# Norm sums through TensorE as f16 high and low parts, key blocks placed by DMA, and a new table of ticks

## The chip, the core and the metric

One core of one Trainium2 chip runs the whole program. TensorE (PE) multiplies matrices and writes to PSUM banks, VectorE (DVE), ScalarE (ACT) and GpSimd (POOL) work element by element, SyncE (SP) issues DMAs. Each engine has its own queue of instructions, taken in order; semaphores order work between engines. The metric is the device time of one execution in microseconds (us): 1703.59 us before the change, the median of 3 runs (1702.45 to 1703.64).

## The reference

The input is x, 4 sequences of 1024 tokens with 256 features. Three blocks are added to it in turn, the first and the third with the same weights:

```
x = x + 0.5 * ffn(layernorm(x))
x = x + attn(layernorm(x))            # attn(y) = y + scan(...) @ w_out + b_out
x = x + 0.5 * ffn(layernorm(x))

ffn:   h = silu(x@w1.T * s1) * (x@w2.T * s2)     # ternary weights, 1024 hidden
       h = gelu(h@h1.T * s3); h = gelu(h@h2.T * s4); return h@w3.T * s5
layernorm:  m = mean(x); v = var(x); (x - m) / sqrt(v + 1e-5)
attn:  n = layernorm(x) * ln_g + ln_b            # its own norm
       q, k, v, beta = split(n @ w_qkvb + b); beta = sigmoid(beta); k = k / max(|k|, 1e-6)
       per head (16 heads of 16) and token t:    # a delta-rule scan over 1024 tokens
         S = S + outer(beta_t * (v_t - S k_t), k_t);  o_t = S q_t
```

## The kernel before

Features lie on the 128 partitions (256 features are two halves side by side), tokens on the free axis. The tokens are cut into 8 slabs of 512 columns (128 tokens of 4 sequences), and each slab into two half slabs of 256 columns, the 16 "parts" of the attention. In a part the scan goes in 4 chunks of 16 tokens. Feed-forward work comes in 20 "calls" of up to 448 columns, a call mixing columns of the first and the second feed-forward block. Its weights are fp8, its inputs f16 pairs: a value is split into a high f16 part and the rest as a low f16 part, and both go through the same matmul, one after the other, into the same bank.

**Frames and ticks.** A frame f is one call beside one attention part. It has 88 ticks, one for each feed-forward slot of TensorE (4 matmuls: slots 0 to 15 the first layer with its gate, 16 to 47 and 48 to 79 the two hidden layers, 80 to 87 the last). Every engine runs the same loop over frames and ticks (`in_order`) and emits at each tick first the norm's parts due there (`ln`), then the attention's (`attention`), then its share of the feed-forward slot some ticks back (`ffn`, lag 2 on ScalarE, 5 on GpSimd, 1 on VectorE). So the numbers in the tables (`E_RETR`, `E_STATE`, `E_QK`, `E_KK`, `LN_ATT`, `ffn_ln` and so on) are no times: they set the order on each engine's queue, and the semaphores do the rest.

**The norm.** Each part and each call has one norm, 36 in all. GpSimd adds the two feature halves of x into `feature_sum` (L579), TensorE multiplies it with the constant matrix `average` (L1103, float32), which gives the mean on all partitions; VectorE centres (L866), ScalarE squares (L687), GpSimd adds the squares' halves (L583), TensorE averages again (L1103), ScalarE takes the root (L693), VectorE the reciprocal (L875, in four quarters for a call) and the product (L884). For a call ScalarE then casts `xn_hi` (L701) and GpSimd subtracts for `xn_lo` (L586); the next call's first matmul waits for that (`ln_lo`).

**The scan.** For each chunk VectorE turns the keys into `KTr` (L975) and, after TensorE's `retrieve` (L1202), solves the chunk's updates in 8 steps (L998, L1000) and turns them into `Uz` (L1005). ScalarE copies the turned keys as 4 diagonal blocks of 32 partitions into `Kz` (`make_kz`, L767). TensorE's `update` (L1211) multiplies both onto the state; VectorE splits the state into f16 parts (L1012 to L1016) and ScalarE spreads these in 4 copies (L783) for the next `retrieve`. Rows of key and query products (`kk`, `qk`) are made by GpSimd (`pairs`, L629), split by ScalarE and GpSimd (L797, L637) except for the short key rows, and summed over a head by TensorE (L1188 to L1191).

**SyncE** loads weights and x at the start; later it only stores a finished slab and refills its buffer, each behind its waits.

Of the kernel before, what the change touches and what calls it, by code (L numbers as in the profile page):

```python
# [137 lines left out]

ATT_BANKS = 3
Q_, K_, V_, B_ = range(4)  # L140
E_RETR = [2, 22, 43, 66]
E_STATE = [16, 37, 58, 83]
E_PROJ = {K_: 41, Q_: 46, V_: 46, B_: 41}
E_NORM = 42
E_OUT = 49
E_QK = [0, 3, 7, 5, 21, 10, 21, 16, 22, 28, 31, 27, 31, 38, 39, 41]
KK_ROWS = [t for m in range(C // 2 - 1, -1, -1) for t in (2 * m, 2 * m + 1) if t]
E_KK = dict(zip(KK_ROWS, [57, 60, 60, 64, 64, 70, 74, 77, 75, 80, 84, 86, 87, 89, 84]))


PAIR_LEAD = {"whole": 1, "half": 22}
HIGH_LEAD, LOW_LEAD = 9, 6
ACT_LAG, POOL_LAG, DVE_LAG = 2, 5, 1
# [3 lines left out]
E_KQ_HIGH, E_K_LOW, E_Q_LOW = 59, 74, 71  # L157
E_O_LOW = 80
# [13 lines left out]
def ffn_ln(at):  # L172

    return dict(sum=at, mean=at + 4, center=at + 4, square=at + 4, sq_sum=at + 3, var=at + 9, root=at + 10, recip0=at + 10, recip1=at + 11, recip2=at + 11, recip3=at + 13, norm=at + 17, apply=at + 26, low=at + 24)


def half_ln(at):

    return dict(sum=at + 5, mean=at + 2, center=at + 3, square=at + 8, sq_sum=at + 5, var=at + 7, root=at + 9, recip0=at + 9, recip1=at + 9, recip2=at + 11, recip3=at + 12, norm=at + 13, apply=at + 13, low=at + 14)
# [3 lines left out]
LN_SECOND = dict(sum=20, mean=34, square=37, sq_sum=27, var=39, root=48, apply=60, low=69)  # L183
LN_FFN = 52
# [27 lines left out]
SAVE_LAG = 3  # L212
# [79 lines left out]
def build(nc, x, w, wqkvb, wout, par, out):  # L292
    with ExitStack() as ctx:
# [6 lines left out]
        def sem(name):  # L300
# [10 lines left out]
        average = sb("average", [P, P])  # L311
        head_ones = sb("head_ones", [P, P])
# [11 lines left out]
        feature_sum = roots[:, 1, :]  # L324
        xn_hi = sb("xn_hi", [P, KT_IN, N], F16)
# [43 lines left out]
            "ln_summed", "ln_squared", "ln_sq_summed", "ln_inverted", "ln_normed"))  # L369

# [130 lines left out]
        def _(sp):  # L501
# [23 lines left out]
            for s in range(SLABS - 1):  # L525
# [3 lines left out]
                if s + RING < SLABS:  # L529
                    sp.wait_ge(stored, (s + 1) * 16)  # L530
                    sp.wait_ge(x_loaded, 16 * (s + RING - 1))
                    sp.dma_start(X[:, s % RING, :, :], x[:, s + RING, :, :]).then_inc(x_loaded, 16)
# [8 lines left out]
        def _(pool):  # L541
            pool.memset(average[:, :], 1.0 / HID).then_inc(masks_ready, 1)
            pool.memset(eps[:, 0:1], LN_EPS).then_inc(eps_ready, 1)
# [126 lines left out]
        def _(act):  # L670
# [619 lines left out]
```

## Time and profile before

| | |
|---|---|
| runs, median (lowest, highest) | 1703.59 us (1702.45, 1703.64) |
| the profiled execution's own time | 1703.29 us |
| its span, first to last instruction | 1701.5 us |
| mean granted TensorE clock | 0.998 |
| busy: TensorE, VectorE, ScalarE, GpSimd | 97%, 74%, 74%, 75% |
| TensorE's weight loads | 60% |

The share of an engine is the time in which one of its instructions ran. A matmul's recorded time includes the drain of its pipeline, and the next one starts before it is over; what a matmul costs in a dense stretch is the distance between two starts. A float32 matmul is recorded as two instructions. In the rows below "idle before" is the time that the engine stood still before an instruction, with the instruction that released it; in a merged row of the timeline "x2" means two instructions in a row.

### The profile page before, as it was taken

To read this page: it belongs to the slowest core of one execution; us is meant where nothing else is said; L and a number is where in the kernel's file an instruction comes from. 1 tells how busy PE (TensorE), PEld (TensorE's weight loads), DVE (VectorE), ACT (ScalarE), POOL (GpSimd) and SP (SyncE) were. 2 spreads that over 40 slices of the span, in tenths; PEclk is the share of its full clock that TensorE was granted. 3 is DMA by queue.
4 is the path that set the end of the run, shared out by engine and by line. 5 is a ranking of instruction groups with operands and counts; after the bars stand their busy time and mean duration, and the time that the engine had idled before them with its cause. 6 is when DMAs were issued, how large, how long until landed. Compare 5 with 4: busy or idle time off the path is not lost.

```text
span 1701.5 us, 31307 instructions
## 1 busy us (share of the span) xinstructions
PE 1651.6 (97%) x10385; PEld 1016.2 (60%) x10385; DVE 1258.3 (74%) x3152; ACT 1251.0 (74%) x2510; POOL 1279.5 (75%) x1594
## 2 busy tenths in 40 slices
PE   6989999999999999999999999999999999999999
PEld 5765556565656555565656565555656565655578
DVE  5456787878788787878787887878787878878541
ACT  4668687777778686887777786867877777867654
POOL 4574887969686877869696868778696868687563
PEclk9999999999999999999999999999999999999999
DMA  7200000000000000000000000000000000000000
GB/s 279 75 1 1 1 2 1 2 1 1 1 26 1 1 1 1 26 1 2 1 26 1 2 1 1 1 1 26 1 1 1 2 1 14 1 3 12 13 2 13
DMA packets 5279, 23.26 MB, mean 14 GB/s; under 512 B 640, under 2 KB 1664, under 8 KB 3584
## 3 DMA queue, kind: packets, MB, share of 16 engines
q1 hardware_dynamic: 5120, 21.26, 3.4%
q8 instruction: 85, 1.39, 0.3%
q14 instruction: 74, 0.61, 0.1%
HBM read 17.06 MB, written 4.19 MB: 12 GB/s over the span
## 4 chain that ended last, share of the span: by engine, by line
PE 60%; DVE 12%; POOL 8%; ACT 6%; issue 5%; DVEq 0%; POOLq 0%; ACTq 0%
PE ffn_bank L1152 37%; PE att_bank L1173 6%; PE ffn_bank L1135 5%; PE state_bank L1211 3%; POOL hid_lo L600 3%; POOL pairs L629 2%; DVE terms L998 2%; PE att_bank L1188 2%; PE att_bank L1189 2%; PE att_bank L1220 2%; ACT state_parts L783 2%; PE att_bank L1103 2%; DVE state_bank L1000 2%; DVE roots L875 1%; POOL pairs_lo L637 1%
## 5 line engine op out<-in xcount | busy, mean ns | idle before, releaser
L1152 PE MATMUL ffn_bank<-hid_hi,w_sb 128*128 128x448 f16 (+1 forms) x2880 | 941.0, 337 | 7.6 <-ACT hid L732 3.8
L1152 PE MATMUL ffn_bank<-hid_lo,w_sb 128*128 128x448 f16 (+1 forms) x2880 | 940.9, 337 | 0.0
L600 POOL TENSOR_TENSOR hid_lo<-hid,hid_hi 128x448 f16<-128x448 f32 (+1 forms) x480 | 466.2, 989 | 180.8 <-ACT hid_hi L708 180.6
L1152 PEld LDWEIGHTS ffn_bank<-hid_hi,w_sb 128*128 128x128 fp8e4 x2880 | 285.6, 99 | 210.6 <-issue 10.8
L1152 PEld LDWEIGHTS ffn_bank<-hid_lo,w_sb 128*128 128x128 fp8e4 x2880 | 282.1, 98 | 209.2 <-issue 14.7
L629 POOL TENSOR_TENSOR pairs<-KQ 128x288 f32<-128x288 f32 (+15 forms) x496 | 319.9, 667 | 108.2 <-DVE KQ L925 105.5
L637 POOL TENSOR_TENSOR pairs_lo<-pairs,pairs_hi 128x448 f16<-128x448 f32 (+15 forms) x416 | 319.7, 784 | 31.5 <-ACT pairs_hi L797 31.5
L708 ACT CAST hid_hi<-hid 128x448 f16<-128x448 f32 (+1 forms) x480 | 240.1, 537 | 35.7 <-DVE hid L897 32.9
L732 ACT ACTIVATE hid<-ffn_bank,par_sb 128x448 f32<-128x448 f32 (+1 forms) x320 | 175.6, 600 | 110.9 <-PE ffn_bank L1152 103.9
L797 ACT CAST pairs_hi<-pairs 128x448 f16<-128x448 f32 (+15 forms) x416 | 168.6, 439 | 81.4 <-POOL pairs L629 76.2
L1135 PE MATMUL ffn_bank<-xn_hi,w_sb 128*128 128x448 f16 (+1 forms) x640 | 211.7, 340 | 16.2 <-DVE hid L897 9.0
L1135 PE MATMUL ffn_bank<-xn_lo,w_sb 128*128 128x448 f16 (+1 forms) x640 | 211.2, 339 | 0.0
L783 ACT COPY state_parts<-own_parts 32x512 f16<-32x512 f16 x256 | 157.2, 614 | 33.4 <-DVE own_parts L1016 28.7
L1000 DVE TENSOR_REDUCE state_bank<-terms 128x16 f32<-128x32 f32 (+7 forms) x512 | 159.4, 311 | 17.6
L962 DVE TENSOR_TENSOR qk_u<-att_bank,U_sb 128x32 f32<-128x32 f32 (+15 forms) x256 | 111.2, 434 | 68.1 <-PE att_bank L1189 68.1
L998 DVE TENSOR_TENSOR terms<-NK,state_bank 128x32 f32<-128x32 f32 (+7 forms) x512 | 152.5, 298 | 9.8
L964 DVE TENSOR_REDUCE O_in<-qk_u 128x32 f32<-128x32 f32 (+15 forms) x256 | 112.5, 439 | 8.8
L1173 PE MATMUL att_bank<-xn,wqkvb_sb 128*128 128x256 f32 x512 | 115.8, 379 | 0.9 <-ACT xn L698 0.9
L897 DVE SCALAR_TENSOR_TENSOR hid<-ffn_bank,par_sb,gate 128x448 f32<-128x448 f32 (+1 forms) x160 | 100.7, 638 | 19.6 <-ACT gate L719 15.3
L948 DVE TENSOR_TENSOR NK<-att_bank,beta 128x448 f32<-128x448 f32 (+14 forms) x240 | 96.9, 417 | 18.0 <-PE att_bank L1189 12.6
L875 DVE RECIPROCAL roots<-roots 128x112 f32<-128x112 f32 (+2 forms) x90 | 82.8, 970 | 37.0 <-ACT roots L693 37.0
L719 ACT ACTIVATE gate<-ffn_bank,par_sb 128x448 f32<-128x448 f32 (+1 forms) x160 | 96.7, 605 | 16.0 <-PE ffn_bank L1135 13.9
(95 smaller groups left out, 2220.7 us busy)
## 6 DMA issues: line engine op xcount, KB each, us to landing
NK<-in_w SPq DMA_DIRECT2D x11, 1024.0 KB, 5.9
X<-in_x SPq DMA_DIRECT2D x7, 512.0 KB, 3.7
out<-X SPq DMA_DIRECT2D x7, 512.0 KB, 2.6
wqkvb_sb<-in_wqkvb SPq DMA_DIRECT2D x1, 1024.0 KB, 8.5
X<-in_x SPq DMA_DIRECT2D x2, 256.0 KB, 6.5
out<-X SPq DMA_DIRECT2D x2, 256.0 KB, 2.1
wout_sb<-in_wout SPq DMA_DIRECT2D x1, 256.0 KB, 9.6
par_sb<-in_par SPq DMA_DIRECT2D x1, 24.0 KB, 2.5
```

The source lines that it names most:

```text
L600: pool.tensor_tensor(hid_lo[layer % 2][:, m, 0:call.width], hid[:, u % HID_BUFFERS, 0:call.width], hid_hi[layer % 2][:, m, 0:call.width], ...
L629: pool.tensor_tensor(packed(pair(pairs, q, dot), n), later, earlier, ALU.mult).then_inc(pairs_made if dot in SPLIT else pairs_ready, 1)
L637: pool.tensor_tensor(pair(pairs_lo, i, dot), pair(pairs, DOT[dot], dot), pair(pairs_hi, i, dot), ALU.subtract).then_inc(pairs_ready, 1)
L708: act.copy(hid_hi[layer % 2][:, m, 0:call.width], hid[:, u % HID_BUFFERS, 0:call.width]).then_inc(hid_hi_ready, 1)
L732: act.activation(hid[:, (u + i) % HID_BUFFERS, cols], ffn_ps(call, j), ACT.Gelu, scale=p(("h1_s", "h2_s")[layer - 1], m)).then_inc(ffn_rea ...
L783: act.copy(state_parts[rows, :, :, rows], own_parts[rows, :, :, :]).then_inc(state_ready, 1)
L797: act.copy(pair(pairs_hi, i, dot), pair(pairs, DOT[dot], dot)).then_inc(pairs_hi_ready, 1)
L998: nc.vector.tensor_tensor(part, rows, known.to_broadcast([P, 2, GB, n]), ALU.mult).then_inc(solve_step, 1)
L1000: nc.vector.tensor_reduce(u_view[:, :, 2 * m:n].rearrange("p g v -> p v g"), part, AX.X, ALU.add).then_inc(solve_step, 1)
L1135: mm = nc.tensor.matmul(ffn_ps(call, k), weight(name, kk, m), v[:, kk, cols], start=kk == 0 and part == 0, stop=kk == KT_IN - 1 and part == 1)
L1152: mm = nc.tensor.matmul(ffn_ps(call, j), weight(name, kk, 2 * pair + i), v[:, kk, cols], start=kk == 0 and part == 0, stop=kk == KT_FF - 1 ...
L1173: mm = nc.tensor.matmul(ps[:, g * HALF:(g + 1) * HALF], wqkvb_sb[:, k, j * P:(j + 1) * P], xn[:, k, cols], start=k == 0, stop=k == KT_IN - 1)
```

## The change

It has three parts.

1. In every norm but the first, ScalarE casts `feature_sum` to f16 (`sum_high`, `sq_high`), GpSimd subtracts that from the sum for the f16 rest (`sum_low`, `sq_low`), and TensorE multiplies both with `average16`, two f16 matmuls into one bank in place of the float32 one. The parts lie in `roots[:, 0, :]`.
2. `make_kz` moves from ScalarE to SyncE: 4 DMAs per chunk from `KTr` to `Kz`. SyncE now walks over frames and ticks as well, with the store at tick 3 and the refill at tick 10 of the frame after a slab's last call.
3. The tables of ticks and lags have new numbers.

```diff
-E_RETR = [2, 22, 43, 66]
-E_STATE = [16, 37, 58, 83]
+E_RETR = [1, 19, 42, 65]
+E_STATE = [13, 37, 52, 79]
...
-PAIR_LEAD = {"whole": 1, "half": 22}
-HIGH_LEAD, LOW_LEAD = 9, 6
-ACT_LAG, POOL_LAG, DVE_LAG = 2, 5, 1
+PAIR_LEAD = {"whole": 1, "half": 14}
+HIGH_LEAD, LOW_LEAD = 7, 4
+ACT_LAG, POOL_LAG, DVE_LAG = 3, 5, 1
...
-    return dict(sum=at, mean=at + 4, center=at + 4, square=at + 4, sq_sum=at + 3, var=at + 9, root=at + 10, recip0=at + 10, recip1=at + 11, recip2=at + 11, recip3=at + 13, norm=at + 17, apply=at + 26, low=at + 24)
+    return dict(sum=at, sum_high=at + 5, sum_low=at + 1, mean=at + 3, center=at + 4, square=at + 8, sq_sum=at + 7, sq_high=at + 8, sq_low=at + 9, var=at + 12, root=at + 9, recip0=at + 13, recip1=at + 13, recip2=at + 19, recip3=at + 19, norm=at + 22, apply=at + 23, low=at + 25)
...
-LN_ATT = dict(sum=14, mean=12, center=21, square=22, sq_sum=22, var=31, root=33, recip=33, norm=37, y_recip=41, apply=36, low=37)
+LN_ATT = dict(sum=1, sum_high=4, sum_low=3, mean=4, center=6, square=9, sq_sum=9, sq_high=11, sq_low=15, var=24, root=29, recip=31, norm=31, y_recip=37, apply=35, low=37)
-LN_FFN = 52
+LN_FFN = 61
...
+        average16 = sb("average16", [P, P], F16)
+        sum_parts = roots[:, 0, :].bitcast(F16).rearrange("p (a n) -> p a n", a=2)
...
+            def make_kz(w, c):                                       # SyncE
+                i = w * HCH + c
+                if i:
+                    sp.wait_ge(dstate_ready, i)
+                sp.wait_ge(k_turned, i + 1)
+                for q in range(QUADS):
+                    rows = slice(q * 32, (q + 1) * 32)
+                    sp.dma_start(Kz[rows, :, q * 32:(q + 1) * 32], KTr[rows, c % 2, :, :]).then_inc(kz_ready, 16)
...
+            for f in FRAMES:
+                for e in range(TICKS):
+                    for s in range(SLABS - 1):
+                        if f == call_of(2, s, HALVES - 1).n - 1 and e == E_STORE:
+                            store(s)
+                        if f == call_of(2, s, HALVES - 1).n - 1 and e == E_REFILL and s + RING < SLABS:
+                            refill(s)
+                    for c in range(HCH):
+                        if 0 <= f < PARTS and e == E_RETR[c] + 1:
+                            make_kz(f, c)
...
+                if part == "sum_low" and i:                          # GpSimd; sq_low alike
+                    pool.wait_ge(sum_hi_ready, i)
+                    pool.tensor_tensor(sum_parts[:, 1, 0:n], feature_sum[:, cols], sum_parts[:, 0, 0:n], ALU.subtract).then_inc(sum_lo_ready, 1)
...
+                if part == "sum_high" and i:                         # ScalarE; sq_high alike
+                    act.wait_ge(ln_summed, i + 1)
+                    act.copy(sum_parts[:, 0, 0:n], feature_sum[:, cols]).then_inc(sum_hi_ready, 1)
...
-                    act.copy(Kz[rows, :, q * 32:(q + 1) * 32], KTr[rows, c % 2, :, :]).then_inc(kz_ready, 1)
...
+                    if i:                                            # TensorE, mean and var
+                        nc.tensor.matmul(ps[:, 0:n], average16[:, :], sum_parts[:, 0, 0:n], start=True, stop=False)
+                        nc.tensor.matmul(ps[:, 0:n], average16[:, :], sum_parts[:, 1, 0:n], start=False, stop=True).then_inc(att_filled, 1)
```

The order of instructions at three places of a frame in the middle of the program follows; the lines are those of the kernel concerned, so the same function has other numbers before and after.

GpSimd, early in a frame, around the sum of the attention part's norm (`roots<-X`). Before:

```order
L637 TENSOR_TENSOR pairs_lo<-pairs,pairs_hi 128x256 [waits att_filled,pairs_hi_ready]
L629 TENSOR_TENSOR pairs<-KQ 128x352 [waits pairs_ready]
L600 TENSOR_TENSOR hid_lo<-hid,hid_hi 128x448 [waits hid_hi_ready] x2
L579 TENSOR_TENSOR roots<-X 128x256 [waits ffn_added,ln_normed]
L600 TENSOR_TENSOR hid_lo<-hid,hid_hi 128x448 [waits hid_hi_ready]
L637 TENSOR_TENSOR pairs_lo<-pairs,pairs_hi 128x160 [waits att_filled,pairs_hi_ready]
L637 TENSOR_TENSOR pairs_lo<-pairs,pairs_hi 128x224 [waits att_filled,pairs_hi_ready]
```

In the changed kernel, where `roots<-roots` is the low part of the sum and `roots<-xn` the sum of the squares:

```order
L664 TENSOR_TENSOR pairs<-KQ 128x160 [waits att_filled]
L664 TENSOR_TENSOR pairs<-KQ 128x192 [waits att_filled]
L608 TENSOR_TENSOR roots<-X 128x256 [waits ffn_added,ln_normed]
L615 TENSOR_TENSOR roots<-roots 128x256 [waits sum_hi_ready]
L672 TENSOR_TENSOR pairs_lo<-pairs,pairs_hi 128x128 [waits att_filled,pairs_hi_ready]
L664 TENSOR_TENSOR pairs<-KQ 128x224 [waits pairs_ready]
L664 TENSOR_TENSOR pairs<-KQ 128x256 [waits pairs_ready]
L664 TENSOR_TENSOR pairs<-KQ 128x384 [waits pairs_ready]
L635 TENSOR_TENSOR hid_lo<-hid,hid_hi 128x448 [waits hid_hi_ready]
L612 TENSOR_TENSOR roots<-xn 128x256 [waits ln_squared]
L672 TENSOR_TENSOR pairs_lo<-pairs,pairs_hi 128x96 [waits att_filled,pairs_hi_ready]
L672 TENSOR_TENSOR pairs_lo<-pairs,pairs_hi 128x160 [waits att_filled,pairs_hi_ready]
```

The sum stands earlier among the pair products, the low part right behind it, and the squares' sum before the second low part of the hidden layer.

GpSimd, some ticks later, at the last low parts of the first layer's result (`hid_lo`). Before:

```order
L600 TENSOR_TENSOR hid_lo<-hid,hid_hi 128x448 [waits hid_hi_ready]
L629 TENSOR_TENSOR pairs<-KQ 128x480 [waits pairs_ready]
L600 TENSOR_TENSOR hid_lo<-hid,hid_hi 128x448 [waits hid_hi_ready] x2
L637 TENSOR_TENSOR pairs_lo<-pairs,pairs_hi 128x384 [waits att_filled,pairs_hi_ready]
L629 TENSOR_TENSOR pairs<-KQ 128x512 [waits pairs_ready]
L600 TENSOR_TENSOR hid_lo<-hid,hid_hi 128x448 [waits hid_hi_ready]
L583 TENSOR_TENSOR roots<-xn 128x256 [waits ln_squared]
L637 TENSOR_TENSOR pairs_lo<-pairs,pairs_hi 128x320 [waits att_filled,pairs_hi_ready]
```

In the changed kernel:

```order
L635 TENSOR_TENSOR hid_lo<-hid,hid_hi 128x448 [waits hid_hi_ready]
L672 TENSOR_TENSOR pairs_lo<-pairs,pairs_hi 128x416 [waits att_filled,pairs_hi_ready]
L635 TENSOR_TENSOR hid_lo<-hid,hid_hi 128x448 [waits hid_hi_ready]
L664 TENSOR_TENSOR pairs<-KQ 128x480 [waits pairs_ready]
L635 TENSOR_TENSOR hid_lo<-hid,hid_hi 128x448 [waits hid_hi_ready]
L672 TENSOR_TENSOR pairs_lo<-pairs,pairs_hi 128x288 [waits att_filled,pairs_hi_ready]
L664 TENSOR_TENSOR pairs<-KQ 128x448 [waits pairs_ready]
L664 TENSOR_TENSOR pairs<-KQ 128x512 [waits pairs_ready]
```

The 512-wide pair product has moved from ahead of the last `hid_lo` to behind it.

ScalarE, at the end of a frame, from the Gelus of the second hidden layer's last pair but one on (`state_parts` are the 4 state copies, `xn_hi` the norm for the next call). Before:

```order
L732 ACTIVATE hid<-ffn_bank,par_sb 128x448 [waits hid_lo_ready,ffn_filled] x2
L708 CAST hid_hi<-hid 128x448 [waits ffn_read] x2
L701 CAST xn_hi<-xn 128x2x448 [waits ln_normed]
L732 ACTIVATE hid<-ffn_bank,par_sb 128x448 [waits hid_lo_ready,ffn_filled] x2
L708 CAST hid_hi<-hid 128x448 [waits ffn_read] x2
L797 CAST pairs_hi<-pairs 128x32 [waits att_filled,pairs_made]
L783 COPY state_parts<-own_parts 32x16x32 [waits state_lo_ready]
L783 COPY state_parts<-own_parts 32x16x32 x3
```

In the changed kernel:

```order
L773 ACTIVATE hid<-ffn_bank,par_sb 128x448 [waits hid_lo_ready,ffn_filled]
L749 CAST hid_hi<-hid 128x448 [waits ffn_read] x2
L773 ACTIVATE hid<-ffn_bank,par_sb 128x448 [waits hid_lo_ready,ffn_filled] x2
L749 CAST hid_hi<-hid 128x448 [waits ffn_read] x2
L814 COPY state_parts<-own_parts 32x16x32 [waits state_lo_ready]
L814 COPY state_parts<-own_parts 32x16x32 x3
L742 CAST xn_hi<-xn 128x2x448 [waits ln_normed]
```

The norm's cast has moved from ahead of the last pair's Gelus to behind the state copies, which is the last place before the next call.

## Rows read from the trace of the kernel before

**Rows 1.** Windows: length, busy us of PE, PEld, DVE, ACT, POOL, PEclk, DMA, GB/s.

```profile
778.00:872.00 94.00, 92.81 (x562) 54.63 (x560) 75.38 (x190) 72.11 (x144) 74.80 (x93) 1.00 0.01 1
778.00:806.00 28.00, 27.30 (x186) 15.24 (x184) 24.46 (x77) 23.44 (x53) 26.58 (x35) 1.00 0.01 1
```

**Rows 2.** TensorE's waits, whole program: us in total, times, longest us.

```profile
PE ffn_bank L1135 <- DVE hid L897: 9.0, 23, 0.5
PE state_bank L1211 <- DVE Uz L1005: 5.9, 15, 0.7
```

**Rows 3.** Groups of TensorE, by form: xcount | busy us, mean ns | idle before.

```profile
L1103 PE MATMUL att_bank<-roots,average 128*128 128x448 f32 x64 | 30.3, 556 | 2.3 <-POOL roots L579 2.3
L1103 PE MATMUL att_bank<-roots,average 128*128 128x256 f32 x80 | 26.5, 414 | 3.3 <-POOL roots L583 2.6
```

**Rows 4.** Timeline of TensorE: start us, recorded us, instruction.

```profile
840.99 0.35 PE L1188 MATMUL att_bank<-pairs_hi,head_minus 128*128 128x448 f16 x1
841.18 0.35 PE L1189 MATMUL att_bank<-pairs_lo,head_minus 128*128 128x448 f16 x1
...
846.07 0.92 PE L1103 MATMUL att_bank<-roots,average 128*128 128x448 f32 x2
846.83 0.35 PE L1152 MATMUL ffn_bank<-hid_hi,w_sb 128*128 128x448 f16 x1
```

**Rows 5.** Groups of ScalarE, by form.

```profile
L708 ACT CAST hid_hi<-hid 128x448 f16<-128x448 f32 x384 | 204.7, 570 | 33.8 <-DVE hid L897 31.1
...
L767 ACT COPY Kz<-KTr 32x128 f32<-32x128 f32 x256 | 75.0, 293 | 13.2 <-DVE KTr L975 8.4
```

**Rows 6.** Groups of GpSimd, by form.

```profile
L600 POOL TENSOR_TENSOR hid_lo<-hid,hid_hi 128x448 f16<-128x448 f32 x384 | 398.0, 1055 | 119.3 <-ACT hid_hi L708 119.2
```

**Rows 7.** DMA issues: xcount, KB each, median us from issue to landing.

```profile
out<-X SPq DMA_DIRECT2D x7, 512.0 KB, 2.6
...
wout_sb<-in_wout SPq DMA_DIRECT2D x1, 256.0 KB, 9.6
par_sb<-in_par SPq DMA_DIRECT2D x1, 24.0 KB, 2.5
```

**Rows 8.** Timeline of VectorE, early in the frame and late.

```profile
777.90 0.42 DVE L906 SCALAR_TENSOR_TENSOR X<-ffn_bank,w_half,X 128x192 f32<-128x192 f32 x1 [0.15 <-PE ffn_bank L1152]
...
780.36 0.30 DVE L975 STREAM_TRANSPOSE KTr<-KQ 128x128 f32<-128x128 f32 x1
...
787.82 0.67 DVE L897 SCALAR_TENSOR_TENSOR hid<-ffn_bank,par_sb,gate 128x448 f32<-128x448 f32 x1
...
796.24 0.68 DVE L866 TENSOR_TENSOR xc<-X,att_bank 128x512 f32<-128x512 f32 x1
...
840.50 1.15 DVE L866 TENSOR_TENSOR xc<-X,att_bank 128x512 f32<-128x512 f32 x2 [4.45 <-PE att_bank L1103]
```

**Rows 9.** Timeline of TensorE, same frame and the next one's start.

```profile
788.55 0.36 PE L1135 MATMUL ffn_bank<-xn_hi,w_sb 128*128 128x448 f16 x1 [0.42 <-DVE hid L897]
...
793.07 0.29 PE L1211 MATMUL state_bank<-Uz,Kz 128*128 128x64 f32 x1
...
872.09 0.35 PE L1135 MATMUL ffn_bank<-xn_hi,w_sb 128*128 128x448 f16 x1
```

**Rows 10.** Timeline of ScalarE, end of the frame.

```profile
858.99 0.96 ACT L701 CAST xn_hi<-xn 128x896 f16<-128x896 f32 x1
863.04 1.16 ACT L732 ACTIVATE hid<-ffn_bank,par_sb 128x448 f32<-128x448 f32 x2 [3.09 <-PE ffn_bank L1152]
...
869.91 2.53 ACT L783 COPY state_parts<-own_parts 32x512 f16<-32x512 f16 x4
```

**Rows 11.** Timeline of GpSimd, same frame.

```profile
786.52 2.03 POOL L600 TENSOR_TENSOR hid_lo<-hid,hid_hi 128x448 f16<-128x448 f32 x2
...
838.35 2.03 POOL L600 TENSOR_TENSOR hid_lo<-hid,hid_hi 128x448 f16<-128x448 f32 x2
...
861.12 1.89 POOL L586 TENSOR_TENSOR xn_lo<-xn,xn_hi 128x896 f16<-128x896 f32 x1
```

More of the change, by code:

```diff
@@ L369, in build @@
             "ln_summed", "ln_squared", "ln_sq_summed", "ln_inverted", "ln_normed"))
+        sum_hi_ready, sum_lo_ready, sq_hi_ready, sq_lo_ready = (sem(n) for n in ("sum_hi_ready", "sum_lo_ready", "sq_hi_ready", "sq_lo_ready"))
         ln_hi, ln_lo = sem("ln_hi"), sem("ln_lo")
@@ L524, in _, with store, refill @@
                 sp.dma_start(X[:, s, :, :], x[:, s, :, :]).then_inc(x_loaded, 16)
-            for s in range(SLABS - 1):
+            def make_kz(w, c):
[6 more added lines that the diff above has]
+                    sp.dma_start(Kz[rows, :, q * 32:(q + 1) * 32], KTr[rows, c % 2, :, :]).then_inc(kz_ready, 16)
+            def store(s):
                 sp.wait_ge(ffn_added, (call_of(2, s, HALVES - 1).n + 1) * FFN_V)
                 sp.dma_start(out[:, s, :, :], X[:, s % RING, :, :]).then_inc(stored, 16)
[L529 to L532, printed above, removed]
+            def refill(s):
+                sp.wait_ge(stored, (s + 1) * 16)
+                sp.wait_ge(x_loaded, 16 * (s + RING - 1))
+                sp.dma_start(X[:, s % RING, :, :], x[:, s + RING, :, :]).then_inc(x_loaded, 16)
+            for f in FRAMES:
[8 more added lines that the diff above has]
+                            make_kz(f, c)
             s = SLABS - 1
@@ L542, in _ @@
             pool.memset(average[:, :], 1.0 / HID).then_inc(masks_ready, 1)
+            pool.memset(average16[:, :], 1.0 / HID).then_inc(masks_ready, 1)
             pool.memset(eps[:, 0:1], LN_EPS).then_inc(eps_ready, 1)
@@ L561, in ln @@
                 i, cols = job.i, job.cols
-                total = feature_sum[:, cols].unsqueeze(1)
+                total, n = feature_sum[:, cols].unsqueeze(1), cols.stop - cols.start
                 if part == "sum":
@@ L583, in ln @@
                     pool.tensor_tensor(total, xn[:, 0:1, cols], xn[:, 1:2, cols], ALU.add).then_inc(ln_sq_summed, 1)
+                if part == "sum_low" and i:
+                    pool.wait_ge(sum_hi_ready, i)
+                    pool.tensor_tensor(sum_parts[:, 1, 0:n], feature_sum[:, cols], sum_parts[:, 0, 0:n], ALU.subtract).then_inc(sum_lo_ready, 1)
+                if part == "sq_low" and i:
+                    pool.wait_ge(sq_hi_ready, i)
+                    pool.tensor_tensor(sum_parts[:, 1, 0:n], feature_sum[:, cols], sum_parts[:, 0, 0:n], ALU.subtract).then_inc(sq_lo_ready, 1)
                 if part == "low" and job.kind != "att":
@@ L683, in ln @@
                 n = cols.stop - cols.start
+                if part == "sum_high" and i:
+                    act.wait_ge(ln_summed, i + 1)
+                    act.copy(sum_parts[:, 0, 0:n], feature_sum[:, cols]).then_inc(sum_hi_ready, 1)
+                if part == "sq_high" and i:
+                    act.wait_ge(ln_sq_summed, i + 1)
+                    act.copy(sum_parts[:, 0, 0:n], feature_sum[:, cols]).then_inc(sq_hi_ready, 1)
                 if part == "square":
@@ L1095, in ln @@
                 i, cols = job.i, job.cols
+                n = cols.stop - cols.start
                 if part == "mean":
-                    pe.wait_ge(ln_summed, i + 1)
+                    if i:
+                        pe.wait_ge(sum_lo_ready, i)
+                    else:
+                        pe.wait_ge(ln_summed, 1)
                 if part == "var":
-                    pe.wait_ge(ln_sq_summed, i + 1)
+                    if i:
+                        pe.wait_ge(sq_lo_ready, i)
+                    else:
+                        pe.wait_ge(ln_sq_summed, 1)
                 if part in ("mean", "var"):
                     ps = att_use("ln", i, part)
-                    nc.tensor.matmul(ps[:, 0:cols.stop - cols.start], average[:, :], feature_sum[:, cols], start=True, stop=True).then_inc(att_filled, 1)
+                    if i:
+                        nc.tensor.matmul(ps[:, 0:n], average16[:, :], sum_parts[:, 0, 0:n], start=True, stop=False)
+                        nc.tensor.matmul(ps[:, 0:n], average16[:, :], sum_parts[:, 1, 0:n], start=False, stop=True).then_inc(att_filled, 1)
+                    else:
+                        nc.tensor.matmul(ps[:, 0:n], average[:, :], feature_sum[:, cols], start=True, stop=True).then_inc(att_filled, 1)
             def bank_free(call, j):
```

38 lines of the change are left out of this document (15 added, 23 removed).

## The prediction

> **What bounds the kernel now.** I read the windows first. A frame (one attention half slab beside one feed-forward call) repeats every 94 us, and in one frame TensorE is busy 92.8 us at a granted clock of 1.00, VectorE 75, ScalarE 72, GpSimd 75 [rows 1]. So TensorE sets the length, and what it no longer has to stream is won unless a new wait takes its place. The waits come next: over the whole program TensorE's two steady ones are for VectorE's gate products (`hid`), 9.0 us, and for the solved updates (`Uz`), 5.9 us [rows 2]; together about 1 us of each frame. The other engines have room over a frame, but not everywhere: in its first 28 us GpSimd is busy 26.6 and VectorE 24.5 [rows 1]. That is where the change puts new work, so that stretch and the end of the frame are read instruction by instruction below.
>
> **TensorE: what goes.** A float32 norm matmul is recorded as two instructions. 448 columns wide there are 64 records, so 32 matmuls; 256 wide 80 records, so 40 [rows 3]. Two of the 40 belong to the first norm, which keeps its form: 38 change. Their cost is the distance to the next start, not the recorded duration, which includes the drain. The float32 one of 448 columns starts at 846.07 and its successor at 846.83: 0.76 us. An f16 one of 448 columns starts at 840.99 and its successor at 841.18: 0.19 us [rows 4]. So the pair of f16 matmuls takes 0.38 us and each wide norm matmul saves 0.38; at 256 columns, by columns, 0.43 becomes 0.22 and saves 0.21. 32 x 0.38 + 38 x 0.21 = 12.2 + 8.0 = 20 us. All of it lies in TensorE's own stream. This is the one large term; per frame it is 1.2 us.
>
> **ScalarE.** 256 copies into `Kz` go, 293 ns each: 75 us. 70 casts come, at most 570 ns each (the 448-wide cast; 38 of them are narrower): at most 40 us [rows 5]. ScalarE gets lighter. It is not the bound, so I count nothing for busy time; its order matters below.
>
> **GpSimd.** 70 subtractions come, at most 1.06 us each [rows 6]: under 74 us on an engine with 20% idle time. Two of them per frame (256 wide, by columns 0.6 us each) fall into the first 28 us, in which GpSimd had 28.0 - 26.6 = 1.4 us to spare [rows 1]. They just fit, with no reserve. I take 0 for it, up to +1.2 us a frame (rival 2). Also GpSimd now stands at each subtraction until ScalarE's cast is done, with the pair products queued behind it, and these are what TensorE's dot products wait for.
>
> **The key blocks by DMA.** The trace shows no copy within SBUF by DMA. The nearest rows: 24 KB in 192-byte pieces land 2.5 us after issue, 512 KB written out in 2.6, and 256 KB in the crowded start in 9.6 [rows 7]. The time there is: in the frame shown the keys are turned at 780.36 and the update that reads `Kz` starts at 793.07 [rows 8, 9], 12.7 us later. Four copies one after the other at 2.5 us make 10 us and are hidden; issued together they take far less; at 9.6 us each they would be late. I take the 2.5: these are transfers of 16 KB on idle queues. SyncE now also holds the store and the refill in the same queue. The store at tick 3 waits for a call that ended before the frame began, and the refill 7 ticks on waits for that store (2.6 us); the next block copy comes at tick 20. Nothing is held up. Cost: 0, from below nothing to gain, from above the rival below.
>
> **First stretch of the frame.** TensorE waits here for the gate products: VectorE starts the output adds at 777.90 and reaches the fourth product at 787.82, and TensorE's matmul at 788.55 has waited 0.42 us for it [rows 8, 9]. In the new order the same stretch of VectorE holds the attention norm's centring (0.68 us [rows 8]) and one solve step more, and one row of query products and one of key products less. These nearly cancel; I take 0, between -0.7 and +0.7 us a frame. The wait stays as it is, and it hides the new chain: the attention sum is now summed, cast, subtracted and averaged at ticks 1 to 4, and if TensorE stands a few tenths there, it stands that much less for the gate products.
>
> **End of the frame.** This is the tightest place. The norm of the next call ended early: `xn_lo` was made from 861.12 for 1.89 us, and the call that reads it began at 872.09 [rows 9, 11]; 9 us of room. Now the norm starts 9 ticks later and takes four steps more. On ScalarE the order from the last pair of the second hidden layer on is: two Gelus (1.16 us [rows 10]), two casts (1.1 [rows 5]), the four state copies (2.53), `xn_hi` (0.96 [rows 10]); then GpSimd's `xn_lo` (1.89 [rows 11]): 7.6 us from the moment that TensorE ends that pair. TensorE has eight slots of four matmuls left, 32 x 0.19 = 6.1 us, and six rows of key products: 480 float32 columns at 0.76 per 448, 0.8 us, and one f16 pair of 224, 0.2: 7.1 us. So TensorE is to stand about 0.5 us at each of 17 call starts. VectorE runs on meanwhile, so part of it comes out of the 0.5 us a frame (9.0 over 17 frames [rows 2]) that TensorE waits for gate products. Bounds: -0.2 and +0.5 us a frame; taken +0.25, 4 us in all.
>
> **The update wait.** `Uz` is due at tick 79 in place of 83, ahead of most of the short key rows that stand before it on VectorE today. The 5.9 us may go: -5.9 to +3, taken -3. The start (one more memset) I cost at nothing.
>
> **Sum.** -20 (stream), -3 (`Uz`), +4 (call starts), the rest 0: -19 us on the profiled execution's 1703.3 us, of which the traced span is all but 1.8. That makes 1684. The execution lies 0.3 us under the median of the runs, so 1684 stands for the runs too.
>
> **Rivals.**
> 1. *Faster still.* The new ticks also clear the waits: 20 + 9.0 + 5.9 = 35 us, 1668. For it: both waits are waits for an order on VectorE, which ticks can change. Against: VectorE is 87% busy in the first 28 us.
> 2. *No change: GpSimd binds the first stretch.* Two subtractions (1.2 us) and the standing behind two casts come to a stretch with 1.4 us to spare. If the spare time lies where it doesn't help, the low parts of the hidden layer reach TensorE 1.2 us late in each of 16 frames: +19, about 1703. For it: 26.6 of 28 us busy. Against: the 512-wide pair product, which stands ahead of the last low part of the first hidden layer today, stands behind it in the new order, and has as many columns as both subtractions together.
> 3. *Slower: `xn_lo` late.* If the four state copies start late (they wait for VectorE's split, which stands behind two reciprocals) by L us more, TensorE stands 0.5 + L us at 17 call starts and gets back at most 0.5. It decides from L = 1.2 (17 x 1.2 = 20, the whole gain). At L = 2.2 it is 37 us: 1720. For it: the 9 us of room are gone in the new order. Against: the Gelus and casts take 2.3 us first, and the split may use them.
> 4. *Slower: block copies not hidden.* If the four land 15 us after the turn, 64 updates wait 2 us each: 128 - 20, 1811. Nothing in the rows points to it.
> 5. *Contention.* GpSimd's 448-wide pairs of subtractions take 2.03 us at 786.52, with VectorE at work, and 2.03 us at 838.35, in a stretch in which VectorE idled 4.45 us until 840.50 [rows 8, 11]: no slowdown. The Trainium skill (GPSIMD Engine Reference, section 8, Key points) says that GpSimd shares its SBUF interfaces with VectorE and contends with VectorE instructions of two SBUF inputs; by that rule the new subtractions would cost VectorE as well, and the trace disagrees for GpSimd's side. As a mechanism of this kernel: two subtractions of 0.6 us that stretch VectorE by their full length in its bound stretch add 1.2 us x 16 = 19: about 1703.
>
> **How the numbers follow.** Forecast 0.57 (own range 1675 to 1692); faster still 0.14; GpSimd binds 0.13, of which a little under half with some gain left; `xn_lo` late 0.10; copies 0.02; contention 0.04. The range 1667 to 1703 holds the first two and about two thirds of the third. What can be told from no change is 0.2%, 3.4 us: faster 0.57 + 0.14 + 0.06 = 0.77, same 0.10, slower 0.13.
>
> **What would show it.** Right: the norm matmuls in f16 with starts 0.19 us apart, a frame near 92.9 us, TensorE's waits for `hid` and for `xn_lo` together no more than 1.2 us a frame, `Kz` landing some 3 to 6 us after the turn with no TensorE wait on a DMA. Wrong: a wait of over 1 us at each call's first matmul (rival 3), waits for `hid_lo` or `pairs_lo` in the first 28 us (rival 2), or a wait of the update for a DMA (rival 4).

## The result and the profile after

The changed kernel takes 1734.58 us (median of 4 runs, 1732.11 to 1736.56), the kernel before 1703.03: ratio 1.0184, 95% interval 1.0167 to 1.0202. The forecast was 1684, and faster; the prediction is wrong in sign. The profiled execution's span is 1732.9 us, its mean granted clock 0.989.

The same two windows of a frame as in [rows 1], from one norm to the next and its first 28 us (columns as there):

```profile
881.65:977.03 95.38, 91.10 (x563) 54.03 (x562) 78.75 (x190) 69.35 (x132) 77.45 (x97) 1.00 0.05 15
881.65:909.65 28.00, 26.92 (x186) 15.18 (x185) 24.12 (x75) 20.77 (x46) 27.13 (x39) 1.00 0.14 44
```

TensorE is busy 1.7 us less than in a frame before, yet the frame is 1.4 us longer. The first 28 us, where I had looked, are much the same. TensorE's waits over the whole program, as in [rows 2]:

```profile
PE att_bank L1213 <- ACT xn L739: 45.5, 15, 3.2
PE ffn_bank L1175 <- DVE hid L926: 13.6, 19, 0.8
...
PE att_bank L1140 <- POOL roots L615: 3.6, 2, 2.5
PE ffn_bank L1175 <- POOL xn_lo L621: 3.4, 14, 1.4
...
PE att_bank L1140 <- POOL roots L618: 1.9, 1, 1.9
...
PE state_bank L1251 <- DVE Uz L1034: 0.4, 1, 0.4
```

`Uz` is gone, `hid` has grown by 4.6 us, `xn_lo` is as I took it. The new row on top decides: once per frame, 14 times, TensorE stands 3.2 us at the key projection, which waits for the attention norm's result. The norm around that place, on GpSimd, VectorE, ScalarE and TensorE (start, recorded us, instruction):

```profile
915.82 2.04 POOL L635 TENSOR_TENSOR hid_lo<-hid,hid_hi 128x448 f16<-128x448 f32 x2
917.81 2.16 POOL L672 TENSOR_TENSOR pairs_lo<-pairs,pairs_hi 128x448 f16<-128x448 f32 x2
919.91 2.03 POOL L635 TENSOR_TENSOR hid_lo<-hid,hid_hi 128x448 f16<-128x448 f32 x2
```

```profile
916.05 1.74 DVE L904 RECIPROCAL roots<-roots 128x256 f32<-128x256 f32 x1
917.83 4.66 DVE L913 TENSOR_TENSOR xn<-xc,roots 128x512 f32<-128x512 f32 x1
922.41 0.48 DVE L991 TENSOR_TENSOR qk_u<-att_bank,U_sb 128x320 f32<-128x320 f32 x1
```

```profile
922.53 1.09 ACT L739 ACTIVATE xn<-xn,par_sb,ln_gain 128x256 f32<-128x256 f32 x2 [3.84 <-DVE xn L913]
```

```profile
923.67 1.99 PE L1213 MATMUL att_bank<-xn,wqkvb_sb 128*128 128x256 f32 x8 [3.20 <-ACT xn L739]
```

VectorE's product `xn` takes 4.66 us. GpSimd works from 915.82 to 921.94 without a gap, and is then idle for 5.8 us: 4.11 us of that lie beside the product, and 4.66 - 4.11 = 0.55 us is left for its own work. So at this place the product seems to stand until GpSimd stops. GpSimd's pairs of `hid_lo` keep their length (2.03 us, as in [rows 11]). The reciprocal, with one input, keeps its 1.74 us beside the same run. All such products of 128x512, before and after:

```profile
L884 DVE TENSOR_TENSOR xn<-xc,roots 128x512 f32<-128x512 f32 x20 | 25.1, 1254 | 0.1
```

```profile
L913 DVE TENSOR_TENSOR xn<-xc,roots 128x512 f32<-128x512 f32 x20 | 70.2, 3508 | 0.7
```

Not every such product stands that long. A call's norm in the same frame, product on VectorE and GpSimd beside it:

```profile
881.65 1.68 DVE L913 TENSOR_TENSOR xn<-xc,roots 128x896 f32<-128x896 f32 x1
```

```profile
880.36 2.03 POOL L635 TENSOR_TENSOR hid_lo<-hid,hid_hi 128x448 f16<-128x448 f32 x2 [0.26 <-ACT hid_hi L749]
882.34 2.17 POOL L664 TENSOR_TENSOR pairs<-KQ 128x96 f32<-128x96 f32 x4
```

GpSimd has no gap here either, yet the product is over at 883.33, 0.94 us after the end of the `hid_lo` that was running: it got in behind one instruction, ahead of the rest of the run.

The wait costs a second time. Windows around the first of these stands, at 247.21 (PEclk is the third number from the end):

```profile
240.40:243.80 3.40, 3.40 (x20) 1.66 (x17) 3.37 (x2) 1.83 (x4) 3.40 (x5) 1.00 0.01 2
243.80:247.20 3.40, 0.21 (x2) 0.00 (x0) 3.37 (x4) 1.09 (x2) 1.68 (x2) 0.88 0.00 0
247.20:250.60 3.40, 3.39 (x8) 2.67 (x9) 3.33 (x6) 0.00 (x0) 0.00 (x0) 0.50 0.01 2
250.60:254.00 3.40, 3.40 (x16) 2.33 (x15) 0.82 (x2) 1.57 (x4) 2.52 (x2) 0.62 0.00 0
```

TensorE stood, its granted clock fell to 0.50 (1.2 of 2.4 GHz), and it works on at half speed for a while. Over the program a mean clock of 0.989 is 0.011 x 1732.9 / 0.5 = 38 us at the lower level, or 19 us of work lost; 0.998 before is 3.5 us. So the loss is about 45 us of waits and, by this estimate, 15.5 us of clock, and what the change gains stands against it. The estimate may be high: the execution of the changed kernel with a mean clock of 0.992 took 1732.11 us, 2.3 to 4.5 us less than the three at 0.989, where the same working gives 5.2.

The other terms of the sum, by form, and the block copies (columns as in [rows 3, 6, 7]):

```profile
L1140 PE MATMUL att_bank<-roots,average 128*128 128x448 f16 x32 | 11.3, 353 | 2.5 <-POOL roots L615 2.5
...
L1140 PE MATMUL att_bank<-roots,average 128*128 128x256 f16 x38 | 10.5, 277 | 3.0 <-POOL roots L618 1.9 <-POOL roots L615 1.1
```

```profile
Kz<-KTr SPq DMA_DIRECT2D x256, 16.0 KB, 1.8
```

The norm matmuls are f16 and, by the distance to the next start, take 0.38 us (448 wide) and 0.22 us (256 wide) per pair, as forecast. The block copies land 1.8 us after issue, and no TensorE wait names a DMA.

### The profile page after: what moved, and what is told of

It is laid out like the page before. It is cut to its first block, busy times and chain, and to the rows that moved or that the text cites. A ratio compares the mean times of both kernels' runs of the same rounds, so it can differ in the third digit from the quotient of the medians.

```text
span 1732.9 us, 31448 instructions
## 1 busy us (share of the span) xinstructions
PE 1637.6 (95%) x10385; PEld 1013.5 (58%) x10385; DVE 1308.5 (76%) x3152; ACT 1208.1 (70%) x2324; POOL 1325.6 (77%) x1665
## 4 chain that ended last, share of the span: by engine, by line
PE 67%; DVE 17%; POOL 6%; ACT 4%; issue 4%; DVEq 0%; POOLq 0%; ACTq 0%
PE ffn_bank L1192 38%; PE ffn_bank L1175 10%; PE att_bank L1213 7%; DVE xn L913 4%; PE state_bank L1251 3%; DVE state_bank L1029 2%; DVE terms L1027 2%; DVE qk_u L991 2%; POOL pairs L664 2%; DVE O_in L993 2%; POOL hid_lo L635 2%; PE att_bank L1229 2%; PE att_bank L1228 2%; POOL xn_lo L621 2%; DVE roots L904 2%
## 5 line engine op out<-in xcount | busy, mean ns | idle before, releaser
L635 POOL TENSOR_TENSOR hid_lo<-hid,hid_hi 128x448 f16<-128x448 f32 (+1 forms) x480 | 460.2, 976 | 237.6 <-ACT hid_hi L749 237.6
L664 POOL TENSOR_TENSOR pairs<-KQ 128x384 f32<-128x384 f32 (+15 forms) x496 | 333.4, 694 | 10.0 <-DVE KQ L954 10.0
L672 POOL TENSOR_TENSOR pairs_lo<-pairs,pairs_hi 128x448 f16<-128x448 f32 (+15 forms) x416 | 304.4, 751 | 0.0
L1213 PE MATMUL att_bank<-xn,wqkvb_sb 128*128 128x256 f32 x512 | 132.4, 405 | 45.5 <-ACT xn L739 45.5
L1213 PEld LDWEIGHTS att_bank<-xn,wqkvb_sb 128*128 128x128 f32 x512 | 102.1, 203 | 68.5 <-ACT xn L739 52.2
```

The lines of the kernel that those rows point to most:

```text
L635: pool.tensor_tensor(hid_lo[layer % 2][:, m, 0:call.width], hid[:, u % HID_BUFFERS, 0:call.width], hid_hi[layer % 2][:, m, 0:call.width], ...
L664: pool.tensor_tensor(packed(pair(pairs, q, dot), n), later, earlier, ALU.mult).then_inc(pairs_made if dot in SPLIT else pairs_ready, 1)
L672: pool.tensor_tensor(pair(pairs_lo, i, dot), pair(pairs, DOT[dot], dot), pair(pairs_hi, i, dot), ALU.subtract).then_inc(pairs_ready, 1)
L1213: mm = nc.tensor.matmul(ps[:, g * HALF:(g + 1) * HALF], wqkvb_sb[:, k, j * P:(j + 1) * P], xn[:, k, cols], start=k == 0, stop=k == KT_IN - 1)
```

## Experiments

**Part 2 alone** (`dma_only`): `make_kz` on SyncE in the kernel before; each copy now adds 16 to the count that `update` waits for.

```diff
...
-                        if e == E_RETR[c] + 1:       # ScalarE
-                            make_kz(f, c)
+                        if 0 <= f < PARTS and e == E_RETR[c] + 1:   # SyncE, with store and refill
+                            make_kz(f, c)
...
```

> The kernel before with the second part of the change alone: the four diagonal blocks of a chunk are placed by DMAs from SyncE, with the store and the refill in the same queue. Theory A: the transfers land some 2 us after issue and are hidden, ScalarE loses 75 us of busy time that did not bind: 1697 to 1704 us. Rival D (the DMAs cost: update waits for them, or they slow an engine by their SBUF traffic): a TensorE wait on a DMA, or longer VectorE or GpSimd instructions beside the DMAs, and 1708 us or more.

1702.94 us, ratio 0.9999 (0.9989 to 1.0009). ScalarE's load does not bind, and the copies cost nothing. Rival D falls.

**Part 1 alone** (`f16_only`): f16 sums at the old ticks.

```diff
-LN_ATT = dict(sum=14, mean=12, center=21, square=22, sq_sum=22, var=31,
+LN_ATT = dict(sum=14, sum_high=15, sum_low=16, mean=16, center=21, square=22, sq_sum=22, sq_high=24, sq_low=25, var=31,
...
```

> The kernel before with the first part of the change alone: the norm sums of all but the first norm go to TensorE as f16 high and low parts, each cast and subtraction a tick or two behind its sum, all other ticks as before (the attention mean 4 ticks later, the last call's norm as in the changed kernel). Theory A: TensorE's stream shrinks by 20 us as forecast, and the new casts and subtractions cost little in this order: 1683 to 1692 us. Rival C (the chain through ScalarE and GpSimd costs as much as TensorE gains): TensorE waits for the low parts of the sums or of the hidden layer by 1 us or more a frame, and the time is 1698 us or more.

1758.55 us, ratio 1.0322 (1.0307 to 1.0338): rival C (1698 us or more). TensorE's waits:

```profile
PE att_bank L1127 <- POOL roots L590: 35.3, 18, 5.1
PE att_bank L1229 <- ACT state_parts L799: 17.3, 15, 1.2
PE ffn_bank L1162 <- DVE hid L913: 16.8, 38, 0.5
```

TensorE stands 1.8 us in most frames at the mean of the call's norm, for the sum's low part, and waits more for the state copies too. The 20 us of stream are to be had only in an order that gives the longer chain its time; my ticks here, one or two behind each sum, did not.

**The product with one input** (`one_input`).

```diff
-                    nc.vector.tensor_tensor(xn[:, :, cols], xc[:, :, cols], both(r), ALU.mult)...
+                    nc.vector.tensor_scalar(xn[:, :, cols], xc[:, :, cols], 1.0, None, ALU.mult)...   # attention's norm
```

> The changed kernel, in which the attention norm's product on VectorE (xn from xc and the reciprocal root) reads xc alone and multiplies with 1.0; so the scaling by the root is left out of the result. Everything else, the place in the order too, stays. Theory A (VectorE's instruction with two SBUF inputs stands while GpSimd works without a gap): the product falls from 4.66 us to 0.4 to 0.7 us, TensorE's 3.2 us wait for the projection's input falls under 0.5 us a frame, the stretches at half clock that follow this wait go, and the time is 1672 to 1690 us. Rival B (any VectorE instruction is slowed beside GpSimd, or the place in the order is too late by itself): the product stays over 3 us, or the wait stays, and the time stays within 5 us of 1734.

1734.73 us, ratio to before 1.0187 (1.0172 to 1.0203): the time did not move. The product without GpSimd beside it, and in a frame:

```profile
77.17 0.43 DVE L914 TENSOR_SCALAR xn<-xc 128x512 f32<-128x512 f32 x1
...
915.14 4.38 DVE L914 TENSOR_SCALAR xn<-xc 128x512 f32<-128x512 f32 x1
```

Theory A was wrong about the inputs: a one-input form, 0.43 us alone, stands nearly as long, and TensorE still waits up to 2.9 us. Whether a short product would end the loss is still open after this run.

**The projection later** (`proj_later`).

```diff
-E_PROJ = {K_: 36, Q_: 47, V_: 45, B_: 44}
-E_NORM = 41
+E_PROJ = {K_: 41, Q_: 47, V_: 45, B_: 44}
+E_NORM = 44
```

> The changed kernel with the key projection at tick 41 instead of 36 and the key norm at 44 instead of 41; nothing else. Theory A (the 3.2 us at the projection and the half clock after it are the whole loss): the product stays 4.66 us, TensorE has five slots of 0.76 us (3.8 us) to work on meanwhile, the wait goes, and the time is 1675 to 1692 us. Rival B (the wait only shows a delay that VectorE or GpSimd carry anyway, so it comes back at the next place): a wait of 2 us or more a frame appears elsewhere (key norm, key rows, call start) and the time stays above 1715 us.

1824.99 us, ratio 1.0713 (1.0697 to 1.0729). Rival B is right for this remedy:

```profile
PE state_bank L1251 <- DVE Uz L1034: 69.3, 15, 4.9
PE att_bank L1213 <- ACT O_low L807: 29.0, 15, 1.9
```

The product is still 4.66 us and holds all of VectorE's queue. The projection had covered the update behind it; moved away, it leaves the update to wait 4.9 us for `Uz`. Room before one reader does not help when the queue itself is late.

**GpSimd's run opened** (`qk_later`): two numbers of the table, so that the low parts of two query rows leave the run. The other work on these rows, on VectorE and TensorE too, moves with them.

```diff
-E_QK = [1, 3, 13, 7, 14, 14, 19, 19, 28, 30, 32, 22, 24, 38, 35, 38]
+E_QK = [1, 3, 13, 7, 14, 14, 19, 19, 28, 30, 32, 22, 24, 41, 35, 41]
```

> The changed kernel with the last two long query rows (columns 448 and 512 of the table of query products) at tick 41 instead of 38, so that GpSimd makes their low parts behind the next pair of hidden low parts and not in front of it, and stands idle for some 2 us at the place where VectorE starts the attention norm's product. Theory A (the product stands for as long as GpSimd works without a gap, whatever the number of its inputs): the product takes 0.6 to 0.8 us in place of 4.66, the norm ends some 3 to 4 us earlier, TensorE's wait for the projection's input falls from 3.2 us to under 0.5, the half clock behind it goes, and the time is 1672 to 1692 us. Rival B (VectorE's queue is full at this place anyway): the product is short, but a wait of 2 us or more a frame stays at the projection or appears at the update, and the time is over 1715 us. Rival E (the product is long for a reason of its own, such as its place after the reciprocal): it stays over 4 us, 1734.

1683.06 us, ratio 0.9883 (0.9867 to 0.9900). GpSimd and VectorE at the place, and TensorE's waits there:

```profile
886.78 2.07 POOL L635 TENSOR_TENSOR hid_lo<-hid,hid_hi 128x448 f16<-128x448 f32 x2
889.29 2.11 POOL L635 TENSOR_TENSOR hid_lo<-hid,hid_hi 128x448 f16<-128x448 f32 x2 [0.44 <-ACT hid_hi L749]
```

```profile
888.82 0.69 DVE L913 TENSOR_TENSOR xn<-xc,roots 128x512 f32<-128x512 f32 x1
```

```profile
PE att_bank L1228 <- POOL pairs_lo L672: 7.6, 17, 0.5
...
PE att_bank L1213 <- ACT xn L739: 0.8, 1, 0.8
```

The product starts in a gap of 0.44 us and takes 0.69. The wait is gone, the mean clock is 0.998 again. Against the changed kernel the span falls by 52.5 us: 44.7 of this wait and an estimated 15.5 of clock, less 6.5 for `pairs_lo` (53.7). Theory A holds at this place; B and E fall.

**The product in halves** (`norm_halves`).

```diff
+                        for k in range(KT_IN):
+                            done = nc.vector.tensor_tensor(xn[:, k, cols], xc[:, k, cols], r, ALU.mult)
...
```

> The changed kernel with the attention norm's product as two instructions of 128x256 in place of one of 128x512. Theory A (an instruction of this kind does not begin until GpSimd leaves a gap): the first half takes some 4.4 us (4.11 of GpSimd's run and 0.27 of its own), the second 0.3 us; together as before. Rival F (both engines go on side by side at a lower rate): both halves take about the same, 2.2 to 2.4 us each. The time stays within 6 us of 1734 by both.

```profile
339.53 4.42 DVE L915 TENSOR_TENSOR xn<-xc,roots 128x256 f32<-128x256 f32 x1
339.53 4.75 DVE L915 TENSOR_TENSOR xn<-xc,roots 128x256 f32<-128x256 f32 x2
```

The first half takes 4.42 us, the second the 0.33 that are left: it stands and then runs, it does not run slowly. Rival F falls. (One run, 1731.57 us.)

**The sums in float32 again** (`f32_again`), without the casts and subtractions, all new ticks kept.

```diff
-                    if i:
-                        nc.tensor.matmul(ps[:, 0:n], average16[:, :], sum_parts[:, 0, 0:n], start=True, stop=False)
-                        nc.tensor.matmul(ps[:, 0:n], average16[:, :], sum_parts[:, 1, 0:n], start=False, stop=True)...
...
+                    nc.tensor.matmul(ps[:, 0:n], average[:, :], feature_sum[:, cols], start=True, stop=True)...
```

> The changed kernel with the norm sums as float32 matmuls again: the casts and subtractions are left out, all ticks and the DMA of the key blocks stay. Theory A (in the changed kernel the loss sits in the new order, in which the product meets GpSimd's run): TensorE streams 20 us more, the norms' chains are some 2 us shorter, so the product starts earlier and may meet another piece of GpSimd's run; the time stays over 1715 us if it still meets it. Rival C (the casts and subtractions carry the loss): without them the waits of the changed kernel go and the time is 1700 to 1710 us.

1722.17 us, ratio to before 1.0115 (1.0100 to 1.0130). The product still takes some 4.02 us, and TensorE's wait is 2.4 us:

```profile
PE att_bank L1204 <- ACT xn L739: 33.7, 15, 2.4
```

So the stand is not the new subtractions' doing; the new order has it without them. With float32 sums the kernel is even 12 us faster: 20 us of stream more, against 12 us less of this wait, 5.5 less of waits for the low parts of the sums (3.6 at the start, 1.9 at the end of the program), and an estimated 15.5 less of clock (mean 0.998, since few of the shorter stands are followed by the lower level). Rival C falls; A holds, though I had not seen that this would beat the changed kernel.

**The same in the opened order** (`f32_qk_later`): both edits together.

> The kernel of the run qk_later (two long query rows at tick 41) with the norm sums as float32 matmuls again and without the casts and subtractions. It measures the term of TensorE's stream in an order in which the product does not stand. Theory A (the term is 12.2 + 8.0 = 20 us, all in TensorE's stream): 1703 us, 1700 to 1707, against 1683 for qk_later, with waits like those of qk_later. Rival C (the f16 chain gives part of it back as waits): under 1697 us.

1691.89 us, ratio to before 0.9932 (0.9919 to 0.9946); I had expected 1703. So in a good order the f16 sums are worth 8.8 us (1683.06 against it), not 20. The stream is 20 us shorter, as the starts show. Against that stand waits for the low parts of the sums at the program's start and end (3.6 + 1.9 us, the same as in the changed kernel's rows L615 and L618 above) and 1.3 us more for `pairs_lo`: 6.8 of the 11 us that are given back. The profiled executions differ by 3.5 us of clock as well (0.998 against 1.000), but another execution of `qk_later` at 1.000 took 1683.28 us, so that doesn't explain the rest, and 4 us stay open. And the new tables alone, without the stand, are worth some 11.6 us.

**Two attempts to go on.** `qk3_too` moves a third query row, `low_39` GpSimd's scaling for the residual, both from `qk_later`.

```diff
-E_QK = [1, 3, 13, 7, 14, 14, ...
+E_QK = [1, 3, 13, 13, 14, 14, ...        # qk3_too
-y_recip=37, apply=35, low=37)
+y_recip=37, apply=35, low=39)            # low_39
```

> The kernel of the run qk_later in which the query row of 128 columns also moves, from tick 7 to 13: VectorE makes its product and sum (0.28 and 0.29 us) behind the gate products of the first layer and not among them. TensorE stands 0.79 us a frame for such a gate product there (13.1 us in all). Theory G (that wait is VectorE's queue): the wait falls by 0.4 to 0.57 us a frame and the time is 1674 to 1678 us. Rival H (the time comes back behind: the row's low part, or the wait for the split low parts, which is 7.6 us in qk_later): 1681 to 1685 us.

1697.82 us, ratio 0.9966 (0.9954 to 0.9978), 15 us slower than `qk_later`: rival H's mechanism, far past its 1685. The wait for `hid` fell from 13.1 to 4.0 us as meant, but GpSimd's order changed too:

```profile
PE att_bank L1228 <- POOL pairs_lo L672: 9.5, 18, 1.1
PE ffn_bank L1192 <- POOL hid_lo L635: 9.1, 16, 0.6
PE att_bank L1140 <- POOL roots L615: 8.2, 16, 2.5
```

> The kernel of the run qk_later in which GpSimd's scaling of the norm for the residual (y) stands at tick 39 instead of 37, behind the low parts of the two long query rows and not in front of them. In qk_later GpSimd stands 3.34 us before this scaling for VectorE's second reciprocal, with the low parts queued behind it, and TensorE waits 7.6 us in all for these low parts. Theory G: the low parts are made in GpSimd's idle time, the 7.6 us go, and the time is 1674 to 1679 us. Rival H: the low parts now run when VectorE's next all-SBUF instruction (the key scaling) comes or make the later hidden low parts late, and the time is 1682 us or more.

1681.18 us, ratio 0.9875 (0.9860 to 0.9890), not to be told from `qk_later`: `pairs_lo` fell to 2.5 us, and 4.9 us of waits for ScalarE's `k_sq` came in its place. That lies between the two theories.

**The product on GpSimd** (`norm_gpsimd`): all ticks of the changed kernel, product at tick 33 of GpSimd.

```diff
+                if part == "pool_norm":
+                    pool.wait_ge(ln_inverted, i + 1)
...
+                    pool.tensor_tensor(xn[:, :, cols], xc[:, :, cols], both(roots[:, 1, cols]), ALU.mult).then_inc(ln_normed, 1)
```

> The changed kernel with all its ticks, but the attention norm's product is made by GpSimd itself (tick 33, between the first pair of hidden low parts and the two split low parts) and no longer by VectorE, so that no VectorE instruction of this kind stands beside GpSimd's run. The product is 512 columns wide and should take some 1.2 us on GpSimd, which puts all behind it on GpSimd 1.2 us later. Theory A (the loss of the changed kernel is VectorE standing at this product): the norm ends some 3 us earlier, TensorE's 3.2 us wait for the projection's input goes for the most part, and the time is 1682 to 1698 us. Rival B (the chain to the projection is too long by itself): the wait stays over 2 us, 1720 us or more.

1677.32 us, ratio 0.9851 (0.9835 to 0.9868), the fastest of all: 57 us under the changed kernel, 25 under the one before, and better than I expected.

```profile
793.96 2.04 POOL L640 TENSOR_TENSOR hid_lo<-hid,hid_hi 128x448 f16<-128x448 f32 x2
796.01 1.28 POOL L626 TENSOR_TENSOR xn<-xc,roots 128x512 f32<-128x512 f32 x1
797.25 2.15 POOL L677 TENSOR_TENSOR pairs_lo<-pairs,pairs_hi 128x448 f16<-128x448 f32 x2
799.36 2.03 POOL L640 TENSOR_TENSOR hid_lo<-hid,hid_hi 128x448 f16<-128x448 f32 x2
```

On the engine that would have held it up the product takes 1.28 us in place of 4.66, and a frame is 92.0 us. All other ticks are those of the changed kernel, so the loss came from this product's place on VectorE. What follows on GpSimd is 1.2 us later, and TensorE does not wait for it.

## Why the prediction was wrong

- **The failed step is one that I did not take.** I worked out the end of the frame and its first 28 us and, with "the rest 0", put the attention norm's chain from the product to the key projection at nothing. That chain had room before and has hardly any now. Before, ScalarE's last norm step ended at 815.41 and the projection began at 817.74, 2.3 us later; in the new order without the stand (`qk_later`) it is 0.63 us:

```profile
814.32 1.09 ACT L698 ACTIVATE xn<-xn,par_sb,ln_gain 128x256 f32<-128x256 f32 x2 [1.23 <-DVE xn L884]
817.74 3.62 PE L1173 MATMUL att_bank<-xn,wqkvb_sb 128*128 128x256 f32 x16
```

```profile
889.56 1.10 ACT L739 ACTIVATE xn<-xn,par_sb,ln_gain 128x256 f32<-128x256 f32 x2
891.29 1.89 PE L1213 MATMUL att_bank<-xn,wqkvb_sb 128*128 128x256 f32 x8
```

  The new order took nearly all of the room (0.84 us are left in `f32_qk_later`), the casts and subtractions only 0.2. The product also falls into a longer run of GpSimd and stands 4.66 - 0.69 = 3.97 us: 0.63 of that is hidden, and the rest, 3.3, is TensorE's wait of 3.2. The meeting could be seen in the trace before, where the product stood beside GpSimd's work too (two fences, VectorE and GpSimd):

```profile
812.79 1.50 DVE L884 TENSOR_TENSOR xn<-xc,roots 128x512 f32<-128x512 f32 x1
```

```profile
812.71 2.48 POOL L600 TENSOR_TENSOR hid_lo<-hid,hid_hi 128x448 f16<-128x448 f32 x2 [2.35 <-ACT hid_hi L708]
```

  1.50 us for what takes 0.69 with GpSimd idle, and 2.48 for a pair that takes 2.03: both engines held up. The product began while the first `hid_lo` ran and got in ahead of the second, though GpSimd had no gap between them.
- **Rival 5 (contention)** had the mechanism and was put aside with 0.04, because I read two of GpSimd's rows and not VectorE's products, and priced it by the new subtractions. "No slowdown" was a wrong reading of that trace, as the 2.48 us show. At the attention norm's product of the changed kernel VectorE stands for all that is left of GpSimd's run, old work included, as `qk_later`, `norm_halves` and `f32_again` show. The Trainium skill says more than the page I cited (SBUF — State Buffer, "SBUF: two separate sides"): the shared port pair is an exclusive lock for a VectorE instruction with two SBUF inputs or in a two-port mode, the one that starts first holds it for the whole instruction, and the loser blocks. The runs agree on the blocking. Holding it for one instruction fits the kernel before (1.50 us) and the call norms (1.68 us), where the product got in behind the GpSimd instruction that was running. It does not fit the 4.66 us: the product, begun at 917.83, stood past the end of the pair of `pairs_lo` at 919.97 and to the end of the pair behind it. The 4.38 us of `one_input` fit only if that form ran in a two-port mode, which no view shows.
- **Stream, -20:** right in size by the starts, but 11 us of it are given back (`f32_qk_later`). That 1683.06 of `qk_later` is near my 1684 is partly luck: -8.8 from the sums and -11.6 from the tables, where I had -20 and about 0.
- **`Uz`, -3:** measured -5.5. **Call starts, +4:** measured 3.4, 0.16 us at most starts. **First stretch, 0:** `hid` +4.6, inside the bounds. **Key blocks, 0:** right (`dma_only`). ScalarE's casts (33 us) and GpSimd's subtractions (59 us) lie inside their bounds. Rivals 1 to 4 did not come.
- **The clock** was not in my sum: an estimated 15.5 us, as a consequence of the wait.

Left open: where the 11.6 us of the tables lie, since the listed waits add up to 43 us before and 44 us in `f32_qk_later`; and what decides whether the product gets in behind one GpSimd instruction or stands for the whole run. No run separates the two.

## What to carry to other kernels

When an order is changed, follow every chain into the engine that binds, also those whose reader has merely moved up, and ask of each instruction on the way which other engine's run it will now meet. An instruction whose duration varies between places of the same program is the clue: read its rows by place, on both engines, before a contention is put aside. A slot that avoids the meeting, or the other engine doing the work itself, was worth more here (51 and 57 us) than the shorter stream (8.8).

## What the runs showed of the hardware

- Beside a run of GpSimd without a gap the attention norm's product on VectorE took its own 0.55 us and 4.11 us more, to the end of the run, in 14 frames, and a one-input form 4.38 us in all. At other places of the same program (call norms, 1.68 us) and in the kernel before (1.50 us) it got in behind the one GpSimd instruction that was running. In the kernel before the pair of GpSimd instructions then took 2.48 us in place of 2.03. The reciprocal (1.74 us) and a product with an operand in PSUM (0.51 us for 352 columns beside GpSimd's run in `norm_gpsimd`, 0.52 without in the changed kernel) are not touched.
- After a stand of 3.2 us TensorE worked at the lower clock in 6 of 14 frames, by the projection's recorded time of 3.37 to 3.78 us in place of 1.99 (the granted clock itself is shown for one of them); after one of 2.4 us the projection took longer in 2 of 14 (`f32_again`).
- Four 16 KB copies within SBUF by DMA land 1.8 us after issue, and the time is the same with them (ratio 0.9999 in `dma_only`).
